# Attention batches of a gated cross-attention stack: value sums joined two by two, sixth pair turned ahead of the next batch's scores

**Trace summary.** The page is one execution under the profiler, slowest core; times in us unless marked ns, Lnnn a source line. Parts: engine busy times, 40 slices in busy tenths (PEclk is TensorE's granted clock), DMA queues, the critical chain, the costliest instruction groups (busy, mean ns, idle before and its releaser), DMA issues.

```text
span 1676.1 us, 36435 instructions
## 1 busy us (share of the span) xinstructions
PE 1555.6 (93%) x14186; PEld 1290.3 (77%) x14186; DVE 1109.7 (66%) x2625; ACT 955.4 (57%) x1597; POOL 494.0 (29%) x494
## 2 busy tenths in 40 slices
PE   5999999998998898898999999998999999999986
PEld 3788888876995567786878878776778888888865
DVE  6677777776556554556776777667566666666655
ACT  3666666654554444544665666554475566765653
POOL 1222222205547611552221212204553223442012
PEclk9999999998999998998999999997999999999988
DMA  4111111005630212321211111012120111100020
GB/s 160 43 43 43 43 43 43 2 2 148 189 82 19 56 38 109 87 73 43 65 53 42 54 55 54 2 49 90 38 75 1 39 38 39 38 2 1 2 71 26
DMA packets 40480, 87.99 MB, mean 52 GB/s; under 512 B 7720, under 2 KB 28248, under 8 KB 37112
## 3 DMA queue, kind: packets, MB, share of 16 engines
q1 hardware_dynamic: 38120, 78.96, 14.9%
q0 software_dynamic: 2192, 6.72, 1.4%
HBM read 85.20 MB, written 0.46 MB: 51 GB/s over the span
## 4 chain that ended last, share of the span: by engine, by line
PE 82%; DVE 9%; ACT 3%; POOL 2%; issue 2%; DMA 1%; SPq 0%; DVEq 0%; ACTq 0%; POOLq 0%
PE P L639 40%; PE P L751 16%; PE P L769 8%; PE P L730 7%; PE P L780 2%; PE P L1163 1%; PE P L1154 1%; POOL area L390 1%; PE P L1251 1%; PE P L1135 1%; PE P L1006 1%; POOL win L347 1%; PE P L963 1%; PE P L1104 1%; DVE h L1764 1%
## 5 line engine op out<-in xcount | busy, mean ns | idle before, releaser
L275 POOL TENSOR_TENSOR C<-area,C 128x750 fp32r<-128x750 f32 x92 | 167.3, 1838 | 360.6 <-ACT C L1287 360.6
L1343 ACT ACTIVATE area<-P 125x448 f32<-125x448 f32 x384 | 203.9, 542 | 102.4 <-PE P L751 101.0
L639 PE MATMUL P<-C,ws 128*128 128x500 f32 x864 | 219.2, 403 | 0.5 <-ACT SUP L1328 0.5
L639 PEld LDWEIGHTS P<-C,ws 128*128 128x128 f32 x864 | 160.7, 193 | 36.9 <-issue 7.5
L1929 DVE COPY area<-P 125x448 f32<-125x448 f32 x192 | 119.5, 623 | 92.0 <-PE P L751 91.6
L730 PE MATMUL P<-K,Qm 32*112 32x500 f32 x1728 | 141.6, 418 | 4.7 <-DVE K L1857 1.6
L639 PE MATMUL P<-ws,C 128*125 128x256 f32 x1152 | 145.6, 284 | 0.0
L639 PEld LDWEIGHTS P<-ws,C 128*125 128x125 f32 x1152 | 138.2, 186 | 7.5 <-issue 6.7
L769 PE MATMUL P<-area,v 125*32 125x112 f32 x4608 | 142.7, 264 | 0.8 <-ACT hT L1362 0.7
L769 PEld LDWEIGHTS P<-area,v 125*32 125x32 f32 x4608 | 106.8, 110 | 42.1 <-issue 17.7
L639 PE MATMUL P<-hs,wus_a 128*128 128x448 f32 x444 | 119.8, 390 | 3.7 <-POOL wus_b L323 2.7
(11 more groups left out here) (311 smaller groups left out, 3109.6 us busy)
## 6 DMA issues: line engine op xcount, KB each, us to landing
area<-in_ctxT SPq DMA_DIRECT2D x24, 1500.0 KB, 6.6
wu<-in_up SPq DMA_DIRECT2D x37, 256.0 KB, 3.1
wu<-in_up SPq DMA_DIRECT2D x36, 192.0 KB, 2.9
maskf<-in_mask SPq DMA_DIRECT2D x16, 328.1 KB
wd<-in_down SPq DMA_DIRECT2D x37, 128.0 KB, 2.1
win<-in_wo SPq DMA_DIRECT2D x4, 512.0 KB, 4.6
wd<-in_down SPq DMA_DIRECT2D x18, 96.0 KB, 2.3
maskraw<-in_mask SPq DMA_DIRECT2D x8, 187.5 KB
```

The source lines that it names most:

```text
L275: nc.gpsimd.tensor_tensor(C[:, 1, o, c0:c0 + NCTX // 2], ctxT[:, o, c0:c0 + NCTX // 2], C[:, 0, o, c0:c0 + NCTX // 2].bitcast(F32), ALU.su ...
L639: ins = nc.tensor.matmul(out, w(wi, k), x(xi, k), start=first and j == 0, stop=last and j == 2)
L1343: nc.scalar.activation(PT[0:CT, p % 2, g, 0:4 * PR], P[TURN[g]][0:CT, 0:4 * PR], ACT.Copy).then_inc(sem("pt_act"), 1)
```

**Old kernel.**

| | us |
|---|---|
| median of 3 runs (1674.29 to 1681.8) | 1675.85 |
| the profiled execution, timed | 1678.25 |
| its span in the profile | 1676.1 |

**Task.**

```python
def _L0_xattn_ref(hidden_states, memory_tokens, memory_mask, norm_w, wq, wk, wv, wo, wg):
    x = rmsnorm(hidden_states, norm_w)
    q = (x @ wq.T).reshape(B, L, NH, HD)
    k = (memory_tokens @ wk.T).reshape(B, M, NH, HD)
    v = (memory_tokens @ wv.T).reshape(B, M, NH, HD)
    attn = jnp.einsum('blhd,bmhd->bhlm', q, k) * scale
    attn = jnp.where(memory_mask[:, None, None, :], attn, -jnp.inf)
    attn = jax.nn.softmax(attn, axis=-1)
    out = jnp.einsum('bhlm,bmhd->blhd', attn, v).reshape(B, L, C)
    out = out @ wo.T
    gate = jax.nn.sigmoid(x @ wg.T)
    return gate * out

# the stack: x = x + tanh(g_xattn[l]) * xattn_l(layernorm(x), ctx_2048, ...)
#            x = x + tanh(g_ffn[l]) * ffn_l(layernorm(x), ...)      l = 0..3
```

**Modification.** On TensorE the value sums of pair index 3 move from behind the last key group to directly behind those of pair index 2. The turn of pair index 5 moves ahead of the next batch's first score round, and the value sums of pair indices 4 and 5 stand together ahead of the turn of pair index 6. ScalarE copies pair 5's turned tiles ahead of the exp of pair 6. VectorE takes its share of pair 5's turned tiles ahead of all four pairs' scores of the next batch's first round, where it stood between the second and third.

```diff
@@ TensorE, batch(B)
                     values(B, 2)
                     if more:
+                        values(B, 3)
                         keys_steady(B + 1, 3)
...
                     if ends:
                         pe.wait_ge(sem("s_taken"), 4 * rounds_before(8 * a + B, 1, 2) + 4)
                         project(l, 0, 2)
-                    values(B, 3)
+                    if not more:
+                        values(B, 3)
                     if ends:
                         project(l, 2, 3)
+                    turn(B, 5)
                     if more:
                         score_round(B + 1, 0, 0)
                     values(B, 4)
-                    turn(B, 5)
+                    values(B, 5)
                     turn(B, 6)
-                    values(B, 5)
                     if more:
                         score_round(B + 1, 0, 1)
                     turn(B, 7)
@@ ScalarE, batch(B)
                     sums_taken(B, 0)
+                    copies(B, 5)
                     exps(B, 6)
-                    copies(B, 5)
                     exps(B, 7)
@@ VectorE, batch(B)
                         mask(B + 1)
-                        take_scores(B + 1, 0, 0, (0, 1))
                     turned(B, 5)
                     if more:
-                        take_scores(B + 1, 0, 0, (2, 3))
+                        take_scores(B + 1, 0, 0)
                     turned(B, 6)
```

**Effect.** New time over old: 1.0166, so slower.

| | before | changed |
|---|---|---|
| median, us | 1676.94 | 1704.81 |
| lowest to highest of 4 runs, us | 1674.29 to 1681.8 | 1698.06 to 1711.31 |
| profiled execution: span, us | 1676.1 | 1703.5 |
| its mean granted TensorE clock | 0.966 | 0.961 |

The ratio is 1.0166, with a 95% interval of 1.0138 to 1.0194: the changed kernel is slower by 28 us. The forecast was 1696 us, 1684 to 1704: its direction was right, and the measured time lies 0.8 us above its range.

What follows compares the result with a forecast made beforehand. The prediction took TensorE to bound the attention batches; 1.1 + 0.3 - 0.35 = 1.05 us per batch, times 21, gave 22 us, lowered to 20 for later waits: 1696 us, range 1684 to 1704.

Steps and rivals of the forecast that it cites:

- the wait for a shared PSUM bank: At the sixth pair's turn, second bank: TensorE waits about 1.1 us per batch until ScalarE and VectorE have read it.
- The joins: TensorE's value groups: two of 24 matmuls joined to 48 save about 0.2 us; two joins per batch, some 0.35 us.
- The later exp: ScalarE's seventh exp, put behind the sixth pair's copies, ends about 0.3 us after TensorE wants the seventh turn.
- the forecast's sum: Per batch in the three attention layers: 1.1 + 0.3 - 0.35 = 1.05 us lost.
- the last of the sum: Over 21 batches: 1.05 us each gives 22 us, less a little where later waits take it up: 20 us.

Runs made afterwards that it cites:

- The kernel with the waits in layer 0 alone: The changed kernel with the last key group in bank 1 in layers 2 and 3, layer 0 keeping bank 6; 1683.95 us, ratio 1.0052.

**Why the direction was right and the size too small.**

**The main cause is the wait for a shared PSUM bank, and it was foreseen.** The forecast said that the sixth pair's turn (the transposes of its exponentials), now right behind the last of the six groups in which the next batch's keys are made, would stand still for some 1.1 us at its second bank. That key group was written to the same bank 6, and ScalarE and then VectorE must have read it first. The trace of the changed kernel has this wait 21 times, 1.06 us in layer 0 and 1.21 in layer 3, 24.3 us in all; before it had none. With the key group put into bank 1 and the order of the change kept, the kernel took 1675.99 us, against 1676.11 before the change and 1704.81 changed; the interval of that comparison leaves at most 4 us. With it in bank 7, the turn's third bank, the wait was 0.62 us in layer 0 and 0.77 in layer 3, and the kernel took 1694.2 us. With 0.7 us of value sums put back between keys and turn the wait in layer 3 was 0.30 us and the kernel took 1688.36 us.

TensorE's ordering behind the two readers could be put elsewhere, not left out. The Trainium skill, PSUM — Partial Sum Buffer, section "PSUM bank collisions raise a hardware error", says that the chip does not hold TensorE back from writing into a bank that another engine is reading; software has to order them by semaphores. No run here shows such a collision.

**The joins: gain right in kind, a little smaller.** Value sums of two pairs in one go, twice in a batch, were forecast to save 0.35 us per batch. From start to start a group of 24 value matmuls takes 0.71 us and one of 48 takes 1.28, so the two joins give 0.28 us. The Trainium skill, TensorEngine Tiling (Array Packing), section "Key Properties", says that a change of tiling mode drains TensorE; the value sums use 32-column tiles, keys and transposes the full width, and the 0.14 us per join agree with it. But the order before was not wasteful: moving the fourth pair's value sums alone, the kernel took 1682.85 us, 7 us more than before. They had covered the other engines' work: the next batch's scores now began 0.1 us after VectorE's reading of the fifth key group ended, and the next value sums right behind ScalarE's copy of the first four pairs' sums.

**The later exp: too large.** The forecast gave 0.3 us per batch to the exponentials of the seventh pair, which ScalarE now makes behind its copies for the sixth. TensorE came to the seventh pair's turn 0.14 us late (1.42 us behind values that take 1.28). In layer 3 ScalarE's last copy starts 0.17 us after the sixth pair's turn, the exp 0.44 us later; it lasts 1.53 us, and TensorE goes on 0.15 us behind it. That is 2.29 us, against 2.15 of scores and value sums on TensorE. With the key group in bank 1 it was 0.12 us.

**What the wait itself costs: slightly more than its idle time.** From the start of the turn to the next work it is 2.82 us in layer 3, against 1.48 before: 1.34 us for a wait of 1.21. In the kernel before the next work is the seventh pair's turn:

```profile
1257.42 1.56 PE L751 MATMUL P<-ident,Sk 112*125 112x112 f32 x12
```

With 0.14 for the exp and 0.28 back for the joins that is 1.2 us; from batch to batch 1.12 was measured in layer 3 and 0.99 in layer 0, against 1.05 in the forecast. That the forecast's sum comes so close is in part luck: it had the wait too small by 0.1 to 0.2 us and the exp too large by as much.

**The step that failed is the last of the sum.** The forecast added its terms up to 22 us over the 21 batches, close to the 22.5 that the batches show, and then took 2 us off, because later waits would take some of it up. No such relief shows: the batches grew by their wait and the later exp, less only the joins. And it put the change of all the rest of the kernel at nothing, without a reason: the kernel lost 28 us, so 5 to 6 lie there. The rest differs from run to run with TensorE's granted clock. In the profile of the changed kernel the clock stood at 0.50 (1.2 GHz) for the 16 us from 568 us on, in the unchanged layer 1, where the kernel before had 1.00. Both kernels wait 1.73 us for GpSimd just before. Behind it the clock stood at 0.50 for some 20 us in the changed kernel and for less than 4 in the kernel before. The stretch between the batches of layers 0 and 2 was 10.3 us longer, 1.1 of them a batch's own growth. Of the four runs of the changed kernel the one with a mean clock of 0.966, that of the kernel before, took 1698.06 us, and the one with 0.956 took 1711.31. At the same clock, by that one run, the loss is about 21 us, near the batches' share; so the other 5 to 6 of the 28 us go with the clock. The Trainium skill, TensorE: Matmul & The Clock Gate, section "What's actually happening", says that the gate has these two levels and follows how busy TensorE has been; the two levels agree with the rows.

**What stays open:** whether the waits make low clock more likely. The kernel with the waits in layer 0 alone had a normal stretch in its profile (450.4 us) and took 1683.95 us in the median, 7.5 us over the kernel before, as much as its 7 waits explain; and the kernel before, without these waits, itself took 1672.07 to 1685.36 us on one chip. That speaks for scatter. But the kernels with waits in every layer lay above what their batches explain: the changed one by 5 to 6 us; that with the key group in the turn's third bank by 5 (1694.2 us; batches 0.53 us longer in layer 0 and 0.69 in layer 3, about 13 of 18 us); and that with one join less by 1 to 2 (0.41 and 0.55 us, about 11 of 12 us). The third-bank kernel's profile also had the long stretch, 461.1 us, with the clock at 0.50 in the same 20 us. And the granted clock, in the mean over the runs, was 0.9615 in the changed kernel (4 runs) and 0.963 with the third bank (4), against 0.966 with bank 1 (12) and 0.967 in the kernel before (18). That would fit a link, but the runs are few, and none isolated it.

**What to carry to other kernels.**

Before work is moved next to the producer of a buffer, look up which buffers the two share: here the value sums and scores between a key group and a turn were what hid two other engines' reading of one PSUM bank, and some 0.3 us saved by the joins stood against 1.06 to 1.21 us of waiting. If the order is wanted, rotate the banks first: with the key group in another bank the same order cost nothing that could be measured. Here TensorE was busy 93% of the span, and a wait repeated in each batch was paid in full. A range should leave some microseconds for the clock of stretches that the change never touches.

**What the hardware showed that was not expected.**

TensorE's granted clock in the unchanged layer 1 could differ for some 20 us on end between profiles of the same code. It stood at 0.50 there in the changed kernel's profile and in that with the key group in the turn's third bank, and not in the other six. In the changed kernel and the one before, the same 14 matmuls of 72 columns took 3.26 us at 1.2 GHz and 1.78 us at full clock. These are the rows of the kernel before and of the changed one:

```profile
565.35 1.78 PE L1135 MATMUL P<-win,area 128*128 128x72 f32 x14
```

```profile
572.17 3.26 PE L1137 MATMUL P<-win,area 128*128 128x72 f32 x14
```
